# Early loads and a one-word edge scatter at the start, expert rows added into a DRAM copy at the end of a GNN and expert kernel

## The edit

At the start: the x tiles are loaded from GpSimd's queue, four ahead of the constants and six behind; the first weights are loaded from SyncE after the second x tile. The counts are cleared on VectorE as f32 words. The statistics of odd x tiles are made on VectorE with bn_stats. `put` holds both edge ends as one 32-bit word, read by TensorE as f16 pairs, so that one matmul takes the place of two.

At the end: tiles of an expert are 128, 128 and 120 rows. x2 is also stored to `result_rows` in DRAM, and the token weights to `token_weights`; GpSimd gathers a weight for each expert row, ScalarE scales the row by it, and GpSimd adds it to `result_rows` by an indirect DMA with add. After the last expert `result_rows` is copied to the output, half on each of two queues.

```diff
-ROWS = RT * T
+ROWS = 376
+RSIZE = [P, P, ROWS - 2 * P]
...
-    ye_dram = nc.dram_tensor("expert_rows", (EXPERTS * ROWS, D), F32, kind="Internal").ap()
+    w_dram = nc.dram_tensor("token_weights", (TOPK * (N + 1), 1), F32, kind="Internal").ap()
+    acc_dram = nc.dram_tensor("result_rows", (N + ROWS, D), F32, kind="Internal").ap()
...
+        def result_half(engine, q):
+            rows = slice(q * N // 2, (q + 1) * N // 2)
+            a, b = (t_[rows, :].rearrange("n d -> (n d)").rearrange("(r c) -> r c", c=N * D // 2 // RESULT_RUNS)
+                    for t_ in (out, acc_dram))
+            engine.dma_start(a, b).then_inc(s_od[q], 16)
...  sync
-            for t in range(NT):
-                sp.dma_start(X[:, t, :], x[t * T:(t + 1) * T, :]).then_inc(s_x[t], 16)
+            sp.wait_ge(s_x[1], 16)
             sp.dma_start(W[0][:, :, :], W_ah.rearrange("(k p) n -> p k n", p=P)).then_inc(s_wah, 16)
...
+            for t in range(NT):
+                sp.wait_ge(s_x[t], 16)
+            sp.wait_ge(s_wah, 16)
...
+                    sp.dma_start(acc_dram[(t - 1) * T:t * T, :], x2[:, t - 1, :]).then_inc(s_x2d, 16)
...
+            sp.wait_ge(s_tok, 2)
+            sp.dma_start(w_dram[0:TOPK * N, :].rearrange("(t p k) o -> p t (k o)", p=T, k=TOPK),
+                         wk[:, :, :]).then_inc(s_tw, 16)
...
-            for t in range(NT):
-                sp.wait_ge(s_fin, t + 1)
-                sp.dma_start(out[t * T:(t + 1) * T, :], gg[t][:, 1, :]).then_inc(s_od[t % 3], 16)
+            for q in range(RT):
+                sp.wait_ge(s_add[q], 16 * EXPERTS)
+            result_half(sp, 0)
...  gpsimd
+            for t in range(X_EARLY):
+                g.dma_start(X[:, t, :], x[t * T:(t + 1) * T, :]).then_inc(s_x[t], 16)
...
+            for t in range(X_EARLY, NT):
+                g.dma_start(X[:, t, :], x[t * T:(t + 1) * T, :]).then_inc(s_x[t], 16)
...
-            g.memset(CTf, 0).then_inc(s_ctz, 1)
...
-            for t in range(NT):
-                for k in range(TOPK):
-                    g.indirect_dma_start(out=gg[t][:, k, :], out_offset=None, in_=ye_dram[:, :],
-                                         in_offset=bass.IndirectOffsetOnAxis(
-                                             ap=rowI[:, TOPK * t + k:TOPK * t + k + 1], axis=0)).then_inc(s_g[t], 16)
+            def gather_weights(u):
+                n = RSIZE[u % RT]
+                g.indirect_dma_start(out=wslot[0:n, u:u + 1], out_offset=None, in_=w_dram[:, :],
+                                     in_offset=bass.IndirectOffsetOnAxis(ap=weightI[0:n, u:u + 1], axis=0)
+                                     ).then_inc(s_wsl, 16)
+            def add_rows(u):
+                e, j = divmod(u, RT)
+                n = RSIZE[j]
+                g.wait_ge(s_yee, 2 * u + 2)
+                if j == 0:
+                    for q in range(RT):
+                        if e >= 1:
+                            g.wait_ge(s_add[q], 16 * e)
+                g.indirect_dma_start(out=acc_dram[:, :],
+                                     out_offset=bass.IndirectOffsetOnAxis(ap=resultI[0:n, u:u + 1], axis=0),
+                                     in_=ye[j][0:n, :], in_offset=None, compute_op=ALU.add).then_inc(s_add[j], 16)
+            for j in range(RT):
+                gather_rows(j)
+            for e in range(EXPERTS):
+                if e + 1 < EXPERTS:
+                    for j in range(RT):
+                        gather_rows(RT * (e + 1) + j)
...
+                for j in range(RT):
+                    gather_weights(RT * e + j)
...
+                for j in range(RT):
+                    add_rows(RT * e + j)
...  tensor
-            permuted, transposed = 0, 6
-            for t in range(transposed):
+            permuted = 0
+            for t in range(X_EARLY):
                 xn_transposes(t)
...
-                            for i in range(2):
-                                mp = pe.matmul(PS[:, 4 + i, 0:ST], pick[n % RING][:, i, :], put[n % RING][:, :],
-                                               start=(n == 0), stop=(n == ET - 1))
-                            mp.then_inc(s_perm, 1)
+                            pe.matmul(PS[:, 4, 0:2 * ST], pick[n % RING][:, :], put_ends[n % RING],
+                                      start=(n == 0), stop=(n == ET - 1)).then_inc(s_perm, 1)
...  scalar
+                act.wait_ge(s_wsl, 16 * RT * (e + 1))
...
-                        act.activation(ye[u % 2][:, c * HALF:(c + 1) * HALF], PS[0:T, 6 + c, 0:HALF],
-                                       ACT.Copy).then_inc(s_yee, 1)
+                        act.activation(ye[j][0:n, c * HALF:(c + 1) * HALF], PS[0:n, 6 + c, 0:HALF],
+                                       ACT.Copy, scale=wslot[0:n, u:u + 1]).then_inc(s_yee, 1)
...  vector
+            v.memset(CT_words[:, :], 0.0).then_inc(s_ctz, 1)
...
-                for i, end in enumerate((local1, other1)):
-                    v.tensor_scalar(pick[q][:, i, :], iota1[0:T, 0:P], slot1[:, ds(t, 1)], end[:, ds(t, 1)],
-                                    ALU.is_equal, ALU.mult)
-                v.tensor_scalar(put[q][:, :], iota1[0:T, 0:ST], tile1[:, ds(t, 1)], None,
-                                ALU.is_equal).then_inc(s_pick, 1)
+                v.tensor_scalar(pick[q][:, :], iota1[0:T, 0:P], slot1[:, ds(t, 1)], None, ALU.is_equal)
+                v.tensor_scalar(put[q][:, :], iota1[0:T, 0:ST], tile1[:, ds(t, 1)], ends_word[:, ds(t, 1)],
+                                ALU.is_equal, ALU.mult).then_inc(s_pick, 1)
```

More of the change, by code:

```diff
@@ L67 @@
 RT = 3
-ROWS = RT * T
-assert TOPK * CAP < ROWS and NG * SLOTS >= E + NT * (SLOTS - 1) - SLOTS
+ROWS = 376
+RSIZE = [P, P, ROWS - 2 * P]
+assert TOPK * CAP <= ROWS and NG * SLOTS >= E + NT * (SLOTS - 1) - SLOTS
 def gnn_moe(nc, x, src, dst, W_ah, b_ah, Wl, a_src, a_dst, bl, W_out, b_out, Wg, W1, W2, out):
@@ L164, in gnn_moe @@
                [("vB0_under_low", [P, N], F32), ("Wol", [P, LAYERS * KT, D], F32R)],
[L165 to L168, removed]
+               [("W1h1", [P, KT, 2 * HID], F32R), ("W1l1", [P, KT, 2 * HID], F32R), ("XgTh", [P, KT, ROWS], F32R),
+                ("XgTl", [P, KT, ROWS], F32R), ("ye0", [P, D], F32), ("ye1", [P, D], F32),
+                ("Xg0", [P, D], F32), ("Xg1", [P, D], F32), ("Xg2", [P, D], F32)])
         hsbuf = sb("hsbuf", [T, 4, D // 2], F32)
@@ L178, in gnn_moe @@
                 ("one_row", [T, ET], F16), ("local1", [T, ET], F32), ("other1", [T, ET], F32), ("slot1", [T, ET], F32),
+                ("ends", [T, ET, 2], F16),
                 ("tile1", [T, ET], F32), ("cols", [T, 8, NT], F32), ("gbF", [1, NG], F32), ("gbI", [1, NG], I32),
@@ L188, in gnn_moe @@
                    ("posI", [T, 3, ET], I32)]
-                  + [(f"pick{i}", [T, 2, P], F16) for i in range(RING)] + [(f"put{i}", [T, ST], F16) for i in range(RING)],
+                  + [(f"pick{i}", [T, P], F16) for i in range(RING)] + [(f"put{i}", [T, ST], F32) for i in range(RING)],
                   [(f"oh_src{i}", [P, T], F16) for i in range(2 * GROUP)]
@@ L210, in gnn_moe @@
             for k in ("W", "asB", "junk", "maskb", "hs", "uB", "vB", "xn"))
+        st1, mv1 = tensors["st1"], tensors["mv1"]
         tt, ex, pr = ([tensors[f"{k}{i}"] for i in range(DEPTH)] for k in ("tt", "ex", "pr"))
         pick, put = ([tensors[f"{k}{i}"] for i in range(RING)] for k in ("pick", "put"))
+        ends = tensors["ends"]
+        ends_word = ends[:, :, :].rearrange("p t i -> p (t i)").bitcast(F32)
+        put_ends = [q[:, :].bitcast(F16) for q in put]
         oh_src, oh_dst = ([tensors[f"{k}{i}"] for i in range(2 * GROUP)] for k in ("oh_src", "oh_dst"))
@@ L226, in gnn_moe @@
                                  "oh2", "ohp", "posk", "keep", "rk", "rsub", "rtile"))
-        rslot, tmpk, rowF, edt, actT = (tensors[k] for k in ("rslot", "tmpk", "rowF", "edt", "actT"))
+        rslot, tmpk, tokF, rowc, edt, actT = (tensors[k] for k in ("rslot", "tmpk", "tokF", "rowc", "edt", "actT"))
         EBs, EBh, EBl, Wol = (tensors[k] for k in ("EBs", "EBh", "EBl", "Wol"))
@@ L230, in gnn_moe @@
         ohs, oht = tensors["ohs"], tensors["oht"]
-        y, yT, W1h, W1l, sg, ye = (
-            [tensors[f"{k}{i}"] for i in range(2)] for k in ("y", "yT", "W1h", "W1l", "sg", "ye"))
+        y, yT, W1h, W1l, sg = (
+            [tensors[f"{k}{i}"] for i in range(2)] for k in ("y", "yT", "W1h", "W1l", "sg"))
+        ye = [tensors[f"ye{i}"] for i in range(3)]
         W1s, W2s, W2h, W2l, XgTh, XgTl, acth, actl = (
@@ L248, in gnn_moe @@
             "wout_loaded", "stage6_small_loaded", "zero_row_written", "embT_written"))
-        s_w, s_asB, s_hs, s_xr, s_yd, s_yed = (sems(n, 2) for n in (
-            "w_loaded", "source_row_loaded", "head_loaded", "residual_loaded", "y_written", "expert_rows_written"))
+        s_w, s_asB, s_hs, s_xr, s_yd = (sems(n, 2) for n in (
+            "w_loaded", "source_row_loaded", "head_loaded", "residual_loaded", "y_written"))
```

(171 more changed lines are left out.)

106 lines of the change are left out of this document (54 added, 52 removed).

## What the kernel has to compute

```python
x1 = relu(layernorm(x) @ W_ah + b_ah)                       # (1250, 768)
for W, a_s, a_d, b in layers:                               # three layers, four heads of 192
    h = (x1 @ W).reshape(N, H, C)
    e = leaky_relu(as_n[src] + ad_n[dst], 0.2)              # 20000 edges and self loops
    p = exp(e - segment_max(e, dst)[dst]); alpha = p / segment_sum(p, dst)[dst]
    xs.append(relu(segment_sum(alpha * h[src], dst) + b))
x2 = x + relu(concat(xs) @ W_out + b_out)
xf = layernorm(x2); scores, idx = top_k(xf @ Wg, 2); weights = softmax(scores)
capacity = int(1.2 * 1250 / 8)                              # 187 for each expert and choice
for k in range(2):
    xg = xpad[buf]                                          # token numbers by expert and place
    h = xg @ W1[e]; ye = (h[..., :256] * silu(h[..., 256:])) @ W2[e]
    out = out.at[buf].add(w_buf * ye, mode='drop')
return x2 + out
```

## The kernel as it stood

| what | value |
|---|---|
| time, median of 3 (lowest, highest) | 1488.19 us (1485.15, 1490.01) |
| span of the profiled execution; no time of its own beside it | 1489.8 us |
| busy: TensorE / VectorE / ScalarE / GpSimd | 88% / 74% / 34% / 6% |
| granted TensorE clock | 9 or more tenths in 36 slices, lower only near 1200 us and in the last four |
| chain that ended last, by engine | PE 45%, VectorE 19%, DMA 4%, issue 4%, GpSimd 2% |
| DMA bytes | 152.77 MB, mean 103 GB/s |
| a 1875 KB store (`emb_t`), issue to landing | 13.4 us |
| an expert's W1 load (1536 KB), issue to landing | 8.5 us |

### Profiler output for the unedited kernel

The page is one execution under the profiler, slowest core; times in us unless marked ns, Lnnn a source line. Parts: engine busy times, 40 slices in busy tenths (PEclk is TensorE's granted clock), DMA queues, the critical chain, the costliest instruction groups (busy, mean ns, idle before and its releaser), DMA issues.

```text
span 1489.8 us, 20048 instructions
## 1 busy us (share of the span) xinstructions
PE 1307.8 (88%) x7017; PEld 1097.1 (74%) x7017; DVE 1098.4 (74%) x2456; ACT 506.9 (34%) x799; POOL 82.7 (6%) x90
## 2 busy tenths in 40 slices
PE   2799999999899979999999999999999967999900
PEld 1455666666455549999988999989999967999900
DVE  5699899999689799999998889865344464544323
ACT  6200233333111115454545554562111114554400
POOL 2300000000000000000000000000000002111041
PEclk9999999999999999999999999999999978999955
DMA  5300004021032431223231824124333327666255
GB/s 149 108 1 0 16 22 170 26 78 49 13 109 88 147 97 42 65 76 121 74 122 42 306 70 141 67 85 113 94 94 86 91 87 200 223 201 208 78 160 181
DMA packets 100008, 152.77 MB, mean 103 GB/s; under 512 B 36804, under 2 KB 66836, under 8 KB 99920
## 3 DMA queue, kind: packets, MB, share of 16 engines
q1 hardware_dynamic: 71548, 113.75, 24.8%
q10 hardware_dynamic: 18420, 20.74, 4.4%
q0 software_dynamic: 9952, 17.11, 4.1%
HBM read 111.35 MB, written 40.18 MB: 102 GB/s over the span
## 4 chain that ended last, share of the span: by engine, by line
PE 45%; DVE 19%; DMA 4%; issue 4%; POOL 2%; ACT 1%; POOLq 0%; DVEq 0%; ACTq 0%
PE PS L656 16%; PE PS L731 13%; DVE junk L1189 9%; DVE pr L1232 4%; PE PS L765 3%; PE PS L767 3%; PE PS L766 3%; DVE tt L1224 3%; POOL gg L503 2%; DMA gg<-expert_rows,rowI 1%; DMA asB<-logit_rows 1%; PE PS L759 1%; PE PS L642 1%; DMA expert_rows<-ye 1%; PE PS L603 1%
## 5 line engine op out<-in xcount | busy, mean ns | idle before, releaser
L656 PE MATMUL PS<-hs,pr 125*125 125x193 f32 x2400 | 406.6, 330 | 21.4 <-DVE pr L1232 15.3
L656 PEld LDWEIGHTS PS<-hs,pr 125*125 125x125 f32 x2400 | 394.2, 189 | 31.1 <-issue 16.1
L563 PE MATMUL PS<-W,x1T 128*125 128x384 f32 x720 | 257.1, 485 | 1.1 <-ACT hsbuf L843 0.6
L886 ACT ACTIVATE ex<-tt,as 125x1250 f32<-125x1250 f32 x120 | 158.0, 1344 | 117.7 <-DVE tt L1224 117.7
L1232 DVE SCALAR_TENSOR_TENSOR pr<-ex,CT 125x1250 f32<-125x1250 f32 x120 | 174.4, 1454 | 15.7 <-ACT ex L886 11.9
L1224 DVE SCALAR_TENSOR_TENSOR tt<-uB,as,vB 125x1250 f32<-125x1250 f32 x120 | 181.3, 1512 | 0.0
L563 PEld LDWEIGHTS PS<-W,x1T 128*125 128x125 f32 x720 | 133.2, 187 | 64.2 <-ACT hsbuf L843 1.2
L1189 DVE CUSTOM_DVE_ANT_0 junk<-asB,NEG 125x1250 bf16<-125x1250 f32 x120 | 168.3, 1453 | 12.6 <-DMA asB<-logit_rows 12.4
L580 PE MATMUL PS<-oh_dst,oh_src 128*125 128x417 f16 x600 | 131.9, 341 | 13.2 <-DVE oh_dst L1138 13.2
L580 PEld LDWEIGHTS PS<-oh_dst,oh_src 128*125 128x125 f16 x600 | 80.8, 136 | 77.5 <-issue 25.1
L539 PE MATMUL PS<-xnT,W 128*128 128x417 f32 (+1 forms) x216 | 95.9, 532 | 15.1 <-DMA W<-in_L_gnn_W_ah_dram 15.1
(11 more groups left out here) (196 smaller groups left out, 1761.3 us busy)
## 6 DMA issues: line engine op xcount, KB each, us to landing
W1s<-in_L_ffn_W_dram SPq DMA_DIRECT2D x8, 1536.0 KB, 8.5
h_rows<-hsbuf ACTq DMA_DIRECT2D x60, 187.5 KB
hs<-h_rows SPq DMA_DIRECT2D x12, 937.5 KB
emb_t<-embT SPq DMA_DIRECT2D x6, 1875.0 KB, 13.4
EBs<-emb_t SPq DMA_DIRECT2D x60, 187.5 KB, 3.9
expert_rows<-ye ACTq DMA_DIRECT2D x24, 375.0 KB
asB<-logit_rows SPq DMA_DIRECT2D x12, 625.0 KB, 5.1
uB<-uv_rows SPq DMA_DIRECT2D x12, 625.0 KB
```

The costliest lines, as they stand in the source:

```text
L563: mm = pe.matmul(PS[0:T, 6 + i % 2, 0:HALF], x1T[:, k, t * T:(t + 1) * T], W[b][:, k, c * HALF:(c + 1) * HALF], start=(k == 0), stop=(k == ...
L656: mm = pe.matmul(PS[0:T, b, r * 256:r * 256 + CP], pr[u % DEPTH][:, dt * T:(dt + 1) * T], hs[head % 2][:, st, :], start=(st == 0 and r == ...
L886: act.activation(ex[u % DEPTH][:, :], tt[u % DEPTH][:, :], ACT.Exp, bias=as2[:, u:u + 1]).then_inc(s_ex, 1)
```

## Forecast, written ahead of the run

The prediction took TensorE to become the bound in the edge scatter, and a shorter tail after the last expert. Sum: 1488 - 22 (start) - 45 (end) + 4 (experts) = 1425 us, range 1406 to 1448.

## Timing with the edit

Run time went down by 2.9%.

The changed kernel takes 1443.58 us (median; 1441.26 to 1447.82) against 1487.62 us before: ratio 0.9705, 95% interval 0.9683 to 0.9727, so 44 us faster. The profiled execution of the changed kernel has a span of 1443.2 us, 46.6 us under that of before.

A forecast was written before the change was run, and what follows sets the result against it.

The forecast's parts named there:

- The start: From the span's start through the first projection and edge scatter: earlier weights and a faster scatter together save 22 us.
- the earlier weights: First projection: TensorE idles 15.1 us for weights behind ten x tiles; loaded after the second, it begins about 15 us earlier.
- the scatter: Edge columns: two VectorE instructions instead of three, one matmul instead of two; TensorE becomes the bound, about 7 us more saved.
- the clearing of the counts: Just before the edge columns are placed: GpSimd's clearing was said to run alone for 10.5 us.
- The end: From the last expert copy to the span's end: 76 us before, 31 us after, so -45 us.
- the copy at 1414.11 us: Taken as the last expert copy of the kernel before, with 76 us from it to the span's end.
- The experts: Experts' stage: nine GpSimd transfers each instead of three, at 1.25 us, next rows queued behind adds; 4 us charged in all.
- The way to a slower kernel: Experts: three adds taking 32 us instead of fitting 22 us stall seven experts 10 us each; about 1515 us, slower chance 0.04.

## Afterwards

### Why the forecast of 1425 us was 19 us too low

The measured outcome has one main cause on each side. The time fell because the tail behind the last expert shrank from 68.7 to 21.1 us. It fell by 44 us and not by 66 because ten stores of x2 stood in SyncE's DMA queue ahead of the loads that feed the output projection: with those stores issued by ScalarE instead, with the same bytes, the kernel took 1423.07 us. The measured 1443.58 us lies inside the forecast range of 1406 to 1448 us only by the range's width, as nothing in the prediction stands for those stores.

- **The start, forecast -22 us: it moved as forecast there.** The next stage began 22.8 us earlier, and with the start's half of the change alone the kernel was 22.0 us faster. The split was wrong: I gave 15 us to the earlier weights and 7 us to the scatter. With the old scatter put back under the early loads, the stage began 18 us later. So under this order of TensorE's work the scatter carries 18 of the 22.8 us, and the early loads, the clearing and the statistics together about 5. There TensorE's matmuls began 17.4 us earlier than before the change, but VectorE, which was full, placed its first column only 9.5 us earlier and took the same 0.62 to 0.64 us for each. The prediction also said that the clearing of the counts ran alone on GpSimd. It did not: from 41 to 53 us TensorE was busy for 7.4 us, and an instruction of VectorE beside the clearing took 4.37 us instead of 0.68.
- **The end, forecast -45 us: right in mechanism, with two errors of size.** I took the copy at 1414.11 us for the last one. The last copies of the kernel before ended at 1421.13 us, held back by a store whose buffer they needed. From there the tail fell by 47.6 us. Behind it I allowed 31 us, and it was 21.1: the last add was issued at 1422.40 and the output copy at 1428.87, 6.5 us instead of 11; the copy took 13.9 us instead of 16 and 3 for handovers. So the tail before was taken 7 us too long and the tail after 10 us too long. That the difference came out within 3 us is luck.
- **The experts, forecast +4 us: +1.0 us at the last copy.** Experts became 22.9 to 23.3 us long instead of 22.07, through the wait for gathered weights, which GpSimd issues behind its adds and gathers; with the weights gathered one expert ahead they took 22.03 us. By the start of the last expert's second product that had cost 4.8 us, and 3.8 us of it came back behind that, where before the last copies had waited 3.5 us for a store of expert rows.
- **The step that failed: the sum had no term for the x2 stores in the output projection.** They are ten stores of 375 KB, 3.84 MB, and the prediction counts nothing for them. The 22.8 us of the start were lost between the end of attention and the end of the projection, and with the stores left out the kernel took 1422.23 us, 21 us less. With the end's half of the change alone a tile took 22.4 to 25.2 us instead of 20.9, and the kernel was only 25.9 us faster.
- **How the stores cost it.** A chunk load issued behind them landed after up to 11.6 us instead of 9.1, while three buffers of chunks last 10.4 us. TensorE idled 0.4 to 2.6 us in five of seven tiles. Behind some of these holes the granted clock was at its lower level for a few microseconds (0.50 from 1137 to 1140 us), and blocks of 90 matmuls took 17.4 to 18.2 us instead of 15.9. Over those seven tiles the holes were 7.9 us of the loss and the slower matmuls 8.6 us. The Trainium skill, "DMA: Bandwidth & Descriptors", section "Queues, rings and completion order", says that on each DMA engine the descriptors of a ring are consumed in ring order, and that SyncE and ScalarE each own one ring per engine. By that a load is taken up behind a store that was issued before it in its ring, and a store in the other ring does not stand ahead; the trace agrees, with a slowest load of 9.2 us and tiles of 20.9 us once the stores were ScalarE's. But ScalarE also issued them some 11.6 us after the y stores of their tiles, and not together with them, and no run separates the queue from the moment.
- **The way to a slower kernel** was that the three adds of an expert take 32 us. They landed in 5.7 us each at the median, and no copy of an expert's rows waited for one by more than 0.3 us.

### What to carry to other kernels

A store that nothing waits for is not free if it stands in the queue that feeds the bounding engine. Read how long the slowest load takes to land and how long the buffers last (here 9.1 against 10.4 us), and put anything new in another engine's queue: there the same 3.84 MB cost nothing that these times show (1423.07 us against 1422.23 us without them), though they were also issued later. Small holes cost more than their length, as the clock can be low behind them: here 7.9 us of holes came with 8.6 us of slower matmuls. Before counting an early gain towards the end, look for later stages of the same change that add to a path already tight. And an early start is worth little where another engine is full: count that engine's work. The early loads, with the clearing and the statistics moved, were worth about 5 us without the faster scatter.

### What the runs showed of the hardware

- In the kernel before, VectorE's normalising of an x tile took 4.37 us at 49.19 us, beside GpSimd's clearing from 42.64 to 53.16 us, and 0.68 us at 54.25 us. The Trainium skill, "SBUF — State Buffer", section "SBUF: two separate sides", states that the port pair shared by GpSimd and some forms of VectorE's instructions is an exclusive lock, held for a whole instruction by the one that starts first. The trace agrees, as the instruction ended 0.4 us after the clearing. Nothing here shows what the move of the clearing alone is worth.
- Gathering up to 128 numbers of 4 bytes through an indirect transfer took 6.7 us from issue to landing at the median, nearly as long as up to 128 rows of 3 KB (8.0 us). Adding such rows to DRAM took 5.7 us.
- DRAM to DRAM, two copies of 1875 KB from two queues took 13.8 and 13.9 us at once, at 274 GB/s from 1429 to 1443 us. A store of 1875 KB from on-chip memory to DRAM (`emb_t`) took 13.3 us at the median in the same kernel.
